# Second cross attention: second layer's scores from the old tokens and a product of the keys

### Which function is being tuned?

```python
def _L1_xattn_ref(text_embeddings, dinov2_features, ...):
    vis = bitnet_linear(dinov2_features, W_d2v, b_d2v)
    image_embeds = bitnet_linear(vis, W_img, b_img)
    fused = bitnet_linear(text_embeddings, W_txt, b_txt)
    inv_sqrt_e = 1.0 / math.sqrt(e)
    for Wa, ba in ((W_att0, b_att0), (W_att1, b_att1)):
        kv = bitnet_linear(image_embeds, Wa, ba)
        k = jnp.concatenate([kv, kv], axis=-1)
        scores = jnp.einsum('bse,bpe->bsp', fused, k) * inv_sqrt_e
        attn = jax.nn.softmax(scores, axis=-1)
        fused = fused + 0.1 * jnp.einsum('bsp,bpe->bse', attn, k)
    ...
    h = jax.nn.relu(bitnet_linear(concatenated, W_f1, b_f1))
    return bitnet_linear(h, W_f2, b_f2)
```

### Which lines change?

The scores of layer 1 are split by linearity: with F the old tokens, F + 0.1 P0 K0 multiplied by the keys of layer 1 is F K1 + P0 (0.1 K0 K1). The products of the keys (`GM` for the first 128 keys of layer 0, `GT` for the other 26) are made by four matmuls ahead of `turn_weights_b` and copied by ScalarE with the factor 0.1. The copies of the turned keys move ahead with them. F K1 starts the sum in PSUM between the turns of layer 0's probabilities, and the probabilities themselves are then the stationary side of eight more matmuls for each batch. The update of layer 0 is no longer added to `FT` by itself: it is put into banks 6 and 7 after the scores of layer 1, layer 1's update is summed onto it there, and `FT` is updated once. Layer 1 has probability copies of its own, and its tails are turned into banks 1 and 3. `hold_clock(1, 3)` after each turn is gone, the second `hold_clock(4, 8)` too, and a `hold_clock(0, 2)` is new.

```diff
--- before.py
+++ after.py
@@ -247,8 +247,10 @@
         den1 = eb("den1", [R, NT])
         rd1 = eb("rd1", [R, NT])
         P1 = eb("P1", [R, NT, NK])
-        PM1 = eb("PM1", [R, NT * R])
-        PX1 = eb("PX1", [KT, NT * R])
+        PM1 = [eb(f"PM1{l}", [R, NT * R]) for l in range(2)]
+        PX1 = [eb(f"PX1{l}", [KT, NT * R]) for l in range(2)]
+        GM = eb("GM", [R, B, NK])
+        GT = eb("GT", [KT, B, NK])
         WEh = eb("WEh", [R, E, 3, C], F32R)
         OEh = eb("OEh", [R, E, C], F32R)
         early.close()
@@ -594,19 +596,22 @@
                     take_tokens(2, 1, 4)
                 weight_high(n)
             take_tokens(3, 0, 4)
+            act.wait_ge(S("kk_ps"), 1)
+            for l in range(2):
+                act.activation(KKm[l][:, :, :].rearrange("p b c -> p (b c)"), bank(6, B * R, 2 * l * R), ACT.Copy)
+                act.activation(KKt[l][:, :, :].rearrange("p b c -> p (b c)"), bank(7, B * R, 2 * l * R, KT), ACT.Copy).then_inc(S("kk"), 1)
             weight_high(6)
             weight_high(7)
             take_tokens(3, 1, 5)
+            act.wait_ge(S("cross_ps"), 1)
+            act.activation(GM[:, :, :].rearrange("p b k -> p (b k)"), bank(6, NC), ACT.Copy, scale=0.1)
+            act.activation(GT[:, :, :].rearrange("p b k -> p (b k)"), bank(7, NC, rows=KT), ACT.Copy, scale=0.1).then_inc(S("cross"), 1)
             act.wait_ge(S("wterT_ps"), 2)
             act.activation(WQT[5][:, :, :].rearrange("p k c -> p (k c)"), bview(0, FC * 2 * R, 0), ACT.Copy).then_inc(S("wterT"), 1)
             act.activation(WQT[6][:, :, :].rearrange("p k c -> p (k c)"), bview(1, FC * R, 0), ACT.Copy).then_inc(S("wterT"), 1)
             weight_high(8)
             weight_high(9)
 
-            act.wait_ge(S("kk_ps"), 1)
-            for l in range(2):
-                act.activation(KKm[l][:, :, :].rearrange("p b c -> p (b c)"), bank(6, B * R, 2 * l * R), ACT.Copy)
-                act.activation(KKt[l][:, :, :].rearrange("p b c -> p (b c)"), bank(7, B * R, 2 * l * R, KT), ACT.Copy).then_inc(S("kk"), 1)
             weight_high(10)
             weight_high(11)
 
@@ -624,7 +629,7 @@
                 weight_high(12 + 2 * l)
                 for b in range(B):
                     act.wait_ge(S("p1_turned"), 2 * l + b + 1)
-                    act.activation(PX1[:, b * T:(b + 1) * T], bank(6 + b, rows=KT), ACT.Copy).then_inc(S("p1_tail"), 1)
+                    act.activation(PX1[l][:, b * T:(b + 1) * T], bank(2 * b + 1 if l else 6 + b, rows=KT), ACT.Copy).then_inc(S("p1_tail"), 1)
                 weight_high(13 + 2 * l)
             out_high(0)
             out_high(1)
@@ -1028,6 +1033,11 @@
             pe.wait_ge(S("x2"), B)
             hold_clock(3, 8)
             ln_turn_batch(3, 1, 5)
+            pe.wait_ge(S("kk"), 2)
+            for b in range(B):
+                pe.matmul(bank(6, NK, b * NK), KA[0][:, b, 0:KM], KA[1][:, b, :], start=True, stop=True)
+                last = pe.matmul(bank(7, NK, b * NK, KT), KA[0][:, b, KM:NK], KA[1][:, b, :], start=True, stop=True)
+            last.then_inc(S("cross_ps"), 1)
             turn_weights_b()
             column_turn(3)
             spread(3)
@@ -1039,28 +1049,49 @@
                 pe.matmul(bank(4 + b), WQT[2][:, :], QX[:, b * T:(b + 1) * T], start=True, stop=True).then_inc(S("bn_txt"), 1)
 
             pe.wait_ge(S("wterT"), 3)
-            for l in range(2):
-                for b in range(B):
-                    pe.wait_ge(S("fused"), 2 * l + b + 1)
-                    for i in range(TB):
-                        last = pe.matmul(bank(2 * b + i // 2, NK, (i % 2) * NK), FT[:, (b * TB + i) * R:(b * TB + i + 1) * R], KA[l][:, b, :],
-                                         start=True, stop=True)
-                    last.then_inc(S("s1"), 1)
-                pe.wait_ge(S("kk"), 2)
-                hold_clock(4, 8)
-                for b in range(B):
-                    pe.wait_ge(S("p1n"), 2 * l + b + 1)
-                    for i in range(TB):
-                        t = b * TB + i
-                        turn(bank(4 + b, R, i * R), P1[:, t, 0:KM])
-                        last = turn(bank(6 + b, R, i * R, KT), P1[:, t, KM:NK])
-                    last.then_inc(S("p1_turned"), 1)
-                    hold_clock(1, 3)
-                for b in range(B):
-                    pe.wait_ge(S("p1_main"), 2 * l + b + 1)
-                    pe.wait_ge(S("p1_tail"), 2 * l + b + 1)
-                    pe.matmul(bank(2 * b), KKm[l][:, b, :], PM1[:, b * T:(b + 1) * T], start=True, stop=False)
-                    pe.matmul(bank(2 * b), KKt[l][:, b, :], PX1[:, b * T:(b + 1) * T], start=False, stop=True).then_inc(S("upd"), 1)
+            def turn_probabilities(l, b):
+                pe.wait_ge(S("p1n"), 2 * l + b + 1)
+                for i in range(TB):
+                    t = b * TB + i
+                    turn(bank(4 + b, R, i * R), P1[:, t, 0:KM])
+                    last = turn(bank(2 * b + 1 if l else 6 + b, R, i * R, KT), P1[:, t, KM:NK])
+                last.then_inc(S("p1_turned"), 1)
+
+            for b in range(B):
+                pe.wait_ge(S("fused"), b + 1)
+                for i in range(TB):
+                    last = pe.matmul(bank(2 * b + i // 2, NK, (i % 2) * NK), FT[:, (b * TB + i) * R:(b * TB + i + 1) * R], KA[0][:, b, :],
+                                     start=True, stop=True)
+                last.then_inc(S("s1"), 1)
+            pe.wait_ge(S("cross"), 1)
+            hold_clock(4, 8)
+            for b in range(B):
+                turn_probabilities(0, b)
+                for i in range(TB):
+                    pe.matmul(bank(2 * b + i // 2, NK, (i % 2) * NK), FT[:, (b * TB + i) * R:(b * TB + i + 1) * R], KA[1][:, b, :],
+                              start=i % 2 == 0, stop=False, skip_group_check=True)
+            for b in range(B):
+                pe.wait_ge(S("p1_main"), b + 1)
+                pe.wait_ge(S("p1_tail"), b + 1)
+                for i in range(TB):
+                    tile = slice((b * TB + i) * R, (b * TB + i + 1) * R)
+                    pe.matmul(bank(2 * b + i // 2, NK, (i % 2) * NK), PM1[0][:, tile], GM[:, b, :], start=False, stop=False, skip_group_check=True)
+                    last = pe.matmul(bank(2 * b + i // 2, NK, (i % 2) * NK), PX1[0][:, tile], GT[:, b, :], start=False, stop=True, skip_group_check=True)
+                last.then_inc(S("s1"), 1)
+
+            def update(l, b):
+                pe.matmul(bank(6 + b), KKm[l][:, b, :], PM1[l][:, b * T:(b + 1) * T], start=l == 0, stop=False, skip_group_check=True)
+                return pe.matmul(bank(6 + b), KKt[l][:, b, :], PX1[l][:, b * T:(b + 1) * T], start=False, stop=l == 1, skip_group_check=True)
+
+            for b in range(B):
+                update(0, b)
+            for b in range(B):
+                turn_probabilities(1, b)
+            hold_clock(0, 2)
+            for b in range(B):
+                pe.wait_ge(S("p1_main"), 2 + b + 1)
+                pe.wait_ge(S("p1_tail"), 2 + b + 1)
+                update(1, b).then_inc(S("upd"), 1)
             hold_clock(5, 6)
             spread_max(4)
 
@@ -1500,14 +1531,13 @@
                         .then_inc(S("p1n"), 1)
                 for b in range(B):
                     v.wait_ge(S("p1_turned"), 2 * l + b + 1)
-                    v.tensor_copy(PM1[:, b * T:(b + 1) * T], bank(4 + b)).then_inc(S("p1_main"), 1)
-                for b in range(B):
-                    v.wait_ge(S("upd"), 2 * l + b + 1)
-                    ft = FT[:, b * T:(b + 1) * T]
-                    v.scalar_tensor_tensor(ft, bank(2 * b), 0.1, ft, ALU.mult, ALU.add).then_inc(S("fused"), 1)
-                    if l:
-                        v.wait_ge(S("fused"), 2 * (l + 1) + b + 1)
-                        v.tensor_reduce(avga[:, 1 + b:2 + b], ft, AX.X, ALU.max, apply_absolute_value=True)
+                    v.tensor_copy(PM1[l][:, b * T:(b + 1) * T], bank(4 + b)).then_inc(S("p1_main"), 1)
+            for b in range(B):
+                v.wait_ge(S("upd"), b + 1)
+                ft = FT[:, b * T:(b + 1) * T]
+                v.scalar_tensor_tensor(ft, bank(6 + b), 0.1, ft, ALU.mult, ALU.add).then_inc(S("fused"), 1)
+                v.wait_ge(S("fused"), B + b + 1)
+                v.tensor_reduce(avga[:, 1 + b:2 + b], ft, AX.X, ALU.max, apply_absolute_value=True)
             link(v.tensor_reduce(avga[:, 0:1], avg[:, :], AX.X, ALU.max, apply_absolute_value=True))
             v.tensor_reduce(amax[:, 4:5], avga[:, :], AX.X, ALU.max).then_inc(S("amax"), 1)
             largest(4)
```

### Where does the old version spend its time?

The page is one execution under the profiler, slowest core; times in us unless marked ns, Lnnn a source line. Parts: engine busy times, 40 slices in busy tenths (PEclk is TensorE's granted clock), DMA queues, the critical chain, the costliest instruction groups (busy, mean ns, idle before and its releaser), DMA issues.

```text
span 319.9 us, 4120 instructions
## 1 busy us (share of the span) xinstructions
PE 256.7 (80%) x1236; PEld 181.5 (57%) x1238; DVE 240.5 (75%) x610; ACT 153.0 (48%) x390; POOL 163.1 (51%) x204
## 2 busy tenths in 40 slices
PE   1296799988875969578897599869999999997981
PEld 0163456554442639465744487657777876785750
DVE  6959978899349595784658887856886678778796
ACT  3027576655462111354525611636656566575761
POOL 4508287744743142453140353566756686654773
PEclk9999999999997767789997985989999999999997
DMA  7599000000000000000000000000000000000000
GB/s 215 100 282 276 1 4 0 0 2 0 1 0 2 0 0 0 2 0 1 3 0 0 0 2 0 0 3 0 0 0 3 1 0 1 2 0 16 10 25 18
DMA packets 16183, 7.76 MB, mean 24 GB/s; under 512 B 3041, under 2 KB 16033, under 8 KB 16161
## 3 DMA queue, kind: packets, MB, share of 16 engines
q1 hardware_dynamic: 14737, 6.40, 8.0%
q10 hardware_dynamic: 1424, 1.10, 1.1%
HBM read 6.97 MB, written 0.52 MB: 23 GB/s over the span
## 4 chain that ended last, share of the span: by engine, by line
PE 40%; DVE 38%; POOL 10%; ACT 5%; issue 5%; DMA 1%; SPq 0%; DVEq 0%; POOLq 0%; ACTq 0%
PE PS L1125 5%; PE PS L1124 5%; PE PS L1126 5%; POOL PT L397 5%; PE PS L709 4%; DVE ACO L1611 4%; DVE XN L1189 3%; PE PS L956 3%; PE PS L833 2%; DVE mx L1279 2%; POOL ACP L454 2%; DVE stats L1181 2%; DVE ACD L1608 2%; DVE hmx L1527 2%; ACT YS L675 2%
## 5 line engine op out<-in xcount | busy, mean ns | idle before, releaser
L454 POOL TENSOR_TENSOR ACP<-ACP,YS 128x384 f32<-128x384 f32 x48 | 48.5, 1011 | 17.2 <-ACT YS L675 14.8
L675 ACT ACTIVATE YS<-PS,RW 128x384 f32<-128x384 f32 (+2 forms) x96 | 39.8, 472 | 29.5 <-PE PS L1126 24.4
L1608 DVE SCALAR_TENSOR_TENSOR ACD<-PS,RW,ACD 128x128 f32<-128x128 f32 (+2 forms) x88 | 41.4, 471 | 8.5 <-PE PS L1126 6.0
L1124 PE MATMUL PS<-WEh,XTh 128*128 128x512 f32 x96 | 43.0, 448 | 1.8 <-ACT YS L675 1.4
L1125 PE MATMUL PS<-WEl,XTh 128*128 128x512 f32 x96 | 39.7, 413 | 0.0
L1126 PE MATMUL PS<-WEh,XTl 128*128 128x512 f32 x96 | 38.9, 406 | 0.0
L397 POOL TENSOR_SCALAR PT<-PT 128x512 f32<-128x512 f32 x40 | 25.3, 633 | 22.3 <-ACT PT L540 20.2
L411 POOL TENSOR_TENSOR WEl<-WE,WEh 128x384 fp32r<-128x384 f32 x16 | 17.4, 1096 | 33.0 <-ACT WEh L565 33.0
L1279 DVE TENSOR_REDUCE mx<-PS 128x4 f32<-128x616 f32 x32 | 24.6, 792 | 5.1 <-PE PS L784 4.9
L540 ACT ACTIVATE PT<-PS 128x512 f32<-128x512 f32 x40 | 22.4, 598 | 9.4 <-PE PS L819 8.6
L1124 PEld LDWEIGHTS PS<-WEh,XTh 128*128 128x128 f32 x96 | 19.0, 198 | 6.4 <-ACT YS L675 1.8
(11 more groups left out here) (287 smaller groups left out, 587.8 us busy)
## 6 DMA issues: line engine op xcount, KB each, us to landing
WE<-in_L_ffn_q_proj SPq DMA_DIRECT2D x4, 256.0 KB, 5.3
WE<-in_L_ffn_k_proj SPq DMA_DIRECT2D x4, 256.0 KB, 5.4
WE<-in_L_ffn_v_proj SPq DMA_DIRECT2D x4, 256.0 KB, 5.3
OE<-in_L_ffn_o_proj SPq DMA_DIRECT2D x4, 256.0 KB, 5.4
X<-in_x SPq DMA_DIRECT2D x2, 256.0 KB, 3.0
WL<-in_L_xattn_W_f ACTq DMA_DIRECT2D x1, 512.0 KB, 5.0
out<-X SPq DMA_DIRECT2D x8, 64.0 KB, 1.5
WL<-in_L_xattn_W_f ACTq DMA_DIRECT2D x1, 256.0 KB, 5.2
```

The lines of the kernel that those rows point to most:

```text
L454: added = pool.tensor_tensor(acc, first, part(e), ALU.add)
L675: last = act.activation(YS[:, slot, base + off:base + off + z - a], bank(2 + n % RING, z - a, off), ACT.Copy, scale=w[:, t, e:e + 1])
L1124: pe.matmul(bank(k), xh, wh, start=True, stop=False)
L1608: ins = v.scalar_tensor_tensor(acc, src, w, acc, ALU.mult, ALU.add)
```

### How fast was the old version?

| | |
|---|---|
| median of 3 executions | 321.19 us (321.08 to 327.83) |
| profiled execution, its own time | 321.69 us |
| its span in the profile | 319.9 us |
| PE (TensorE matmul) busy | 256.7 us (80%) |
| DVE (VectorE) busy | 240.5 us (75%) |
| ACT (ScalarE) busy | 153.0 us (48%) |
| POOL (GpSimd) busy | 163.1 us (51%) |
| mean granted TensorE clock | 0.929 of full speed |
| chain that ended last | PE 40%, DVE 38%, POOL 10%, ACT 5%, issue 5% |

### Did it help?

New time over old: 1.0377, so slower.

| | before | after |
|---|---|---|
| median | 321.13 us (320.96 to 327.83) | 333.99 us (331.94 to 334.58) |
| profiled execution, its own time | 321.69 us | 334.58 us |
| its span | 319.9 us | 332.8 us |
| PE busy | 256.7 us | 270.3 us |
| mean granted clock | 0.929 | 0.909 |

The ratio is 1.0377, with a 95% interval of 1.0337 to 1.0417: the change made the kernel 12.9 us slower, where 1.1 us had been forecast.

A forecast was written before the change was run, and what follows sets the result against it. Where the change acts, one chain alternating between TensorE and VectorE was taken to bound the kernel. Sum: 321.2 + 2.2 (key products) - 1.0 (attention) = 322.4 us; predicted 322.3 us, range 320.6 to 323.8 us.

The forecast's parts named there:

- The size of a correction matmul: Second attention, layer 1 scores: eight correction matmuls a batch take 2.2 us, priced from score matmuls of the same shape.
- The clock: Granted clock 0.50 at the key products; attention matmuls priced at 1.1 and 2.2 us a batch, no fall named.
- way to the other side: Key products at full clock or clock back sooner, costing 1.1 us; attention gives 1.5 us: 320.8 us; no own chance.
- The key products ahead of the maximum: Ahead of `turn_weights_b` and `column_turn(3)`: four matmuls at clock 0.50 delay the quantised tokens, a loss of 2.2 us.
- The 1.0 us from the shorter dependency chain: Attention: layer 0's update, addition to FT and wait go; last updates start at 159.85 instead of 160.85 us.
- The first maximum of layer 1: Second attention: first batch's complete scores at about 151.6 us, so the first maximum comes 2.3 us earlier than 153.98 us.
- the 3.7 us from it to the first turn: Layer 1, first maximum to first turn: 3.7 us as before, so probabilities could be turned from about 155.8 us.
- the deferred update up to 157.9 us: Layer 0's update at 2.0 to 2.1 us a batch fills TensorE until about 157.9 us, past the turn's old 157.71 us.
- The stages behind: Stages after the attention: should only shift, with no term of their own in the sum.
- slower by over 2%: Whole kernel: outcome given chance 0.02, against 0.97 for within 2% and 0.01 for faster by over 2%.

### Why was the prediction wrong?

The main cause of the 12.9 us is the order of the sixteen correction matmuls (old probabilities of layer 0 times the product of the keys). The changed kernel issues them as 128 rows, 26 rows, 128 rows, 26 rows and so on, 154 columns each. With the same sixteen matmuls grouped, four of 128 rows and then four of 26 rows in each batch (the grouped kernel), the time was 322.56 us instead of 333.99 us, level with the kernel before (ratio 1.0004, 0.9956 to 1.0052). With the 26 rows padded by zeros to 128 and the order left alternating (the padded kernel) it was 320.81 us (ratio 0.9933, 0.9884 to 0.9982).

The loss has two parts, and both come from steps that the prediction took for granted.

**The size of a correction matmul (wrong).** The prediction took 0.27 us from the score matmuls of as many columns, 2.2 us for a batch's eight and so 4.4 us for both batches; they took 8.8 us (151.09 to 159.92 us), 4.8 us when grouped and 4.2 us when padded. Chain of waits of the changed kernel, the correction (128 rows L1078, 26 rows L1079) right behind four matmuls of the same columns without a change of rows (L1071):

```profile
150.04 1.05 PE PS L1071 x8
...
152.72 0.46 PE PS L1078 x2
153.18 0.46 PE PS L1079 x2
```

A change of rows adds 0.19 us; the fifteen inside the correction would make 2.9 us at full clock. The rows of the weight loads show where it goes. The first below is from the changed kernel, whose step in the chain begins at 152.27 us, the second from the padded kernel, whose step begins at 157.61 us:

```profile
152.19 0.29 PEld L1079 LDWEIGHTS PS<-GT,PX 26*128 26x128 f32 x2 [0.16 <-issue]
```

```profile
157.32 0.32 PEld L1084 LDWEIGHTS PS<-GT,PX 128*128 128x128 f32 x2
```

With a change the load begins 0.08 us ahead of its step, behind 0.16 us in which no load runs; without one it begins 0.29 us ahead, while the matmul before is running. The trace before could have told it: in the old updates, which also go from 128 rows (L1062) to 26 (L1063), the first matmul took 0.86 us in the chain and each later one 1.05 us, and the weight loads carry an idle time put down to "issue":

```profile
148.68 0.86 PE PS L1062 x2
149.54 1.05 PE PS L1063 x2
150.59 1.05 PE PS L1062 x2
```

```profile
149.47 0.29 PEld L1063 LDWEIGHTS PS<-PX,KKt 26*128 26x128 f32 x2 [0.76 <-issue]
```

With the updates padded to 128 rows as well as the correction, every step of an update was 0.86 us. The Trainium skill, page TensorEngine Tiling (Array Packing), section Tiling Modes, says that changing the tiling mode drains TensorE; a trace in which the same columns take 0.46 us with the change of rows and 0.26 us without fits that, though none of its rows names a mode or a drain.

**The clock (wrong, and the larger part).** The prediction ran everything behind the start of the attention at full clock and gave no reason for it; only its way to the other side spoke of the clock, as one that returns sooner because TensorE is busier. TensorE was shown busy without a break, yet the granted clock fell from 1.00 to 0.50 during the correction, after eleven of its alternating matmuls had run at full speed, and stayed at 0.50 until about 173 us:

```profile
151.00:153.00 2.00, 2.00 (x11) 1.30 (x9) 0.00 (x0) 0.08 (x1) 0.99 (x1) 1.00 0.02 4
...
157.00:160.00 3.00, 3.00 (x9) 1.76 (x8) 0.05 (x1) 0.22 (x2) 0.00 (x0) 0.50 0.00 0
160.00:165.00 5.00, 5.00 (x6) 1.35 (x6) 2.78 (x6) 2.00 (x9) 1.42 (x1) 0.50 0.00 0
```

From the first tokens to the last update the changed kernel took 36.3 us and the grouped one 25.4 us. Of these 10.9 us, 10.3 us come from the correction on: the correction took 8.8 against 4.8 us, the deferred update of layer 0 8.0 against 4.2 us, the turns behind it 3.6 against 1.9 us, and the dummies and last updates 5.3 against 4.5 us. Twelve gaps that the grouped order saves are 2.3 us of that (12 x 0.19 us), so about 8.0 us are left for the half clock. Nearly all of the rest is the earlier dip to half clock in the first scores (6.6 against 5.9 us from the first tokens to the first turn), which belongs to the execution and not to the order: the kernel before had it too in both traces with its layer-0 update lengthened (3.62 and 4.27 us for eight scores). In the grouped kernel, in the padded one and in the one with the updates padded too, the clock was 1.00 from the correction to the last update. The Trainium skill, page TensorE: Matmul & The Clock Gate, Part 1, has the clock set by how busy the engine has been; here the profile showed it 100% busy, gaps included, and the clock fell all the same, so the profile's busy share is not enough to foresee it.

**The key products ahead of the maximum (mechanism right, effect overestimated).** The prediction charged four matmuls at half clock, 2.2 us, to the start. They took 2.6 us (also here with gaps, where 128-column and 26-column weights follow each other), and the maximum waited 3.2 us instead of 0.7 us. But the first batch of tokens came only 1.1 us later, at 140.54 instead of 139.45 us: the stage had been reached 0.4 us sooner, the clock was already back at 1.00 for the turn of the maximum and its spreading, and the first quantising pass took 0.43 us instead of 1.11 us. It began 0.03 us ahead of GpSimd's run of subtractions (137.84 and 137.87 us), where in the kernel before it began 0.28 us behind it (136.08 and 135.80 us); in the grouped kernel it began 0.28 us behind it too and again took 1.11 us. That the order of these two starts is the reason is my reading. With the key products moved behind the turn and the spread of the maximum the kernel stayed at 333.85 us, so they are not where the 12.9 us went.

**The 1.0 us from the shorter dependency chain (about right, once the order is mended).** The prediction had layer 0's update leave the chain and come back in front of the second turns. In the grouped kernel the second attention takes 25.4 us from the first tokens to the last update, against 25.6 us before. That is a gain of 0.3 us by one trace each; 0.6 us of the difference to 1.0 us are three changes of rows inside the correction (3 x 0.19 us). In the padded kernel, which has none of them, the stretch took 24.6 us, 1.0 us less than before: the forecast term, once the steps cost what it had assumed. The first maximum of layer 1 also came as forecast, 2.2 us sooner after the first tokens in the grouped kernel (12.3 against 14.5 us), where 2.3 us were said. (That maximum and the 3.7 us from it to the first turn give 155.4 us, not the 155.8 us of the prediction, and its sum gives 322.4 us, not 322.3 us; neither changes the forecast, as the deferred update up to 157.9 us is the later one.) The whole padded kernel was 0.7% faster than before (ratio 0.9933, 0.9884 to 0.9982), about 2 us. So the idea of the change is worth 0 to 2 us in this kernel, since TensorE does in series nearly as much more as the wait that it saves.

**The stages behind (wrong by a little).** The prediction had them only shift. In the profiled executions they took 1.2 us longer, 156.0 us from the last update to the end against 154.8 us. No run isolates a cause.

**The way to the other side.** The prediction saw only a full-clock start and a larger attention gain (320.8 us), and gave 0.02 to slower by over 2%. Its sum had no term for a clock that falls, though the window that it quoted from the trace before (132 to 134 us) showed 0.50; a rival in which the new stream of matmuls lost the clock should have stood in it.

What is shown and what is not: that the order of rows brings both parts is shown, by changing nothing else. All eight timed executions of the two kernels with the alternating correction took 331.69 us or more, and all thirty of the grouped, the padded and the all-padded kernel 329.75 us or less. What in the alternating stream makes the clock fall is not settled. Alternation by itself does not do it: in the kernel before, twelve alternating update matmuls of 512 columns in a row kept 1.00, and the eight of them that had been added cost 7.2 us (one execution of each kernel). Short matmuls do not do it either, nor 26 rows, as both are in the grouped kernel. In these runs the fall came only where short matmuls and a change at each of them stand together, and there 0.19 us of every 0.46 us is the gap. That the gaps are what counts is a reading of this, not a measurement. Uninterrupted work alone does not do it: in the padded kernel the profile showed TensorE busy for 16.00 of 16.00 us (156 to 172 us) at 1.00. Nor does the dip in the first scores: the all-padded kernel had it too (0.63 from 148 to 152 us) and kept 1.00 afterwards. It also stays open why the clock did not return during the 8 us of long updates, and why padding the updates too gave 324.23 us and not less than 320.81 us.

### What carries over to other kernels?

Price a matmul by its neighbour as well as by its columns: where contraction rows change between 128 and 26, add the gap that the profile's weight-load rows show, and put matmuls of equal rows next to each other or pad the short operand with zeros, which cost no time that could be seen with the correction alone padded. When new TensorE work consists of short matmuls with such gaps, write a term for half clock over all that follows until the clock returns, even if the engine is never idle. An algebraic trick that shortens a dependency chain by adding TensorE work has to beat the serial time that it adds, before any of this.

### What did the runs show of the hardware that I had not expected?

- A change between 128 and 26 rows costs 0.19 us at full clock, for 154 columns (0.26 to 0.45 us) as for 512 columns (0.86 to 1.05 us), and 0.30 us at half clock (0.81 us against the 0.51 us that the first key product, with no change ahead of it, took there).
- The granted clock fell to 0.50 with the profile's PE share at 100%, in both kernels that alternate rows in the short correction matmuls (in the twelfth matmul of the alternating run in one, in the thirteenth in the other), and in none of the three that group or pad them, by one trace of each.
- Once at 0.50, 8 us of uninterrupted 512-column matmuls that change rows did not bring the clock back in the changed kernel, while twelve of them in a row at 1.00, in the kernel before with its update repeated, did not lose it.
